# An audio tower with segments of 25 layer-1 positions, two sample quads turned in one pass, and re-ordered slots

**Trace summary.** The page is one execution under the profiler, slowest core; times in us unless marked ns, Lnnn a source line. Parts: engine busy times, 40 slices in busy tenths (PEclk is TensorE's granted clock), DMA queues, the critical chain, the costliest instruction groups (busy, mean ns, idle before and its releaser), DMA issues.

```text
span 579.7 us, 11208 instructions
## 1 busy us (share of the span) xinstructions
PE 549.2 (95%) x4191; PEld 517.1 (89%) x4191; DVE 318.1 (55%) x751; ACT 316.5 (55%) x499; POOL 264.4 (46%) x297
## 2 busy tenths in 40 slices
PE   6899999999999999999999999999999996899995
PEld 5697999989999999999999989989898975789995
DVE  4666465565567666856574666554654443612231
ACT  1566666747665675558455846574554423344440
POOL 4674394693248426732754294324423030133443
PEclk9999999999999999999999999999999996799999
DMA  6191000792000000000000000000000069051110
GB/s 178 42 329 41 1 1 11 182 211 43 2 1 11 2 6 1 1 7 1 2 0 7 1 1 2 6 1 1 6 2 5 3 174 223 19 158 38 49 38 11
DMA packets 17519, 26.35 MB, mean 45 GB/s; under 512 B 2172, under 2 KB 13397, under 8 KB 17467
## 3 DMA queue, kind: packets, MB, share of 16 engines
q1 hardware_dynamic: 14155, 15.85, 10.1%
q0 software_dynamic: 3296, 9.78, 7.2%
q10 hardware_dynamic: 16, 0.00, 0.0%
HBM read 17.13 MB, written 9.18 MB: 45 GB/s over the span
## 4 chain that ended last, share of the span: by engine, by line
PE 82%; POOL 7%; DVE 4%; ACT 4%; issue 2%; DMA 1%; SPq 1%; POOLq 0%; DVEq 0%; ACTq 0%
PE ps L759 23%; PE ps L751 9%; PE ps L771 7%; PE ps L748 7%; POOL rstd L597 5%; PE ps L1015 4%; PE ps L824 4%; PE ps L1004 3%; PE ps L1003 3%; PE ps L845 3%; PE ps L815 2%; PE ps L886 2%; PE ps L749 2%; PE ps L753 2%; PE ps L906 2%
## 5 line engine op out<-in xcount | busy, mean ns | idle before, releaser
L603 POOL TENSOR_TENSOR rstd<-ssum,neghalf 128x4 f32<-128x4 f32 (+7 forms) x128 | 116.9, 914 | 194.3 <-DVE ssum L1089 194.1
L759 PE MATMUL ps<-wt,wide 128*128 128x128 f32 (+2 forms) x1248 | 151.0, 275 | 4.6 <-ACT wide L1397 4.6
L1378 ACT ACTIVATE work<-ps 128x512 f32<-128x512 f32 (+7 forms) x128 | 67.2, 525 | 161.3 <-PE ps L753 81.9
L759 PEld LDWEIGHTS ps<-wt,wide 128*128 128x128 f32 (+2 forms) x1248 | 144.2, 184 | 7.5 <-issue 6.2
L1089 DVE TENSOR_REDUCE ssum<-work 128x4 f32<-128x516 f32 (+7 forms) x128 | 76.0, 594 | 69.7 <-ACT work L1378 69.2
L1098 DVE TENSOR_TENSOR work<-ps,rstd 128x512 f32<-128x512 f32 (+7 forms) x128 | 76.2, 595 | 68.5 <-POOL rstd L603 67.8
L1397 ACT ACTIVATE wide<-ps,lncol 128x512 f32<-128x512 f32 (+6 forms) x120 | 109.5, 912 | 5.7 <-PE ps L771 5.3
L597 POOL TENSOR_TENSOR rstd<-var,half 128x10 f32<-128x10 f32 (+2 forms) x39 | 82.9, 2133 | 9.0 <-DVE var L1056 8.4
L1408 ACT ACTIVATE h<-ps,lncol 128x512 f32<-128x512 f32 (+1 forms) x120 | 82.0, 730 | 2.4 <-PE ps L824 2.4
L751 PE MATMUL ps<-wt,h 128*128 128x256 f32 x304 | 74.9, 380 | 0.0
L771 PE MATMUL ps<-ident,work 128*128 128x128 f32 (+2 forms) x424 | 66.2, 270 | 0.5 <-DVE work L1098 0.2
(11 more groups left out here) (227 smaller groups left out, 833.6 us busy)
## 6 DMA issues: line engine op xcount, KB each, us to landing
sorted_tokens<-zero POOLq DMA_DIRECT2D x1, 5886.5 KB, 33.9
W2s<-in_L_ffn_W_dram SPq DMA_DIRECT2D x9, 576.0 KB, 8.7
wide<-in_L_ffn_W_dram SPq DMA_DIRECT2D x8, 576.0 KB
cols<-sorted_tokens SPq DMA_DIRECT2D x13, 96.5 KB, 2.0
xnat<-in_x_dram SPq DMA_DIRECT2D x7, 135.0 KB
wt<-in_L_ffn_b_dram SPq DMA_DIRECT2D x1, 864.0 KB, 4.4
wide<-in_L_tok_conv_w_dram SPq DMA_DIRECT2D x4, 192.0 KB, 3.4
common_sums<-acc POOLq DMA_DIRECT2D x1, 579.0 KB, 5.3
```

What stands on the lines that cost most here:

```text
L603: gp.tensor_tensor(rstd[0:rows, idx, 0:count], ssum[0:rows, idx, 0:count], neghalf[0:rows, 0:count], ALU.pow).then_inc(rstd_done, 1)
L759: last = nc.tensor.matmul(y[0:rows, j * C:(j + 1) * C], h[l - 1][g % 2][:, at:at + rows], wt[:, TAP0[l] + tap, :], start=(tap == 0), stop= ...
L1378: nc.scalar.activation(sq[0:rows, n % 2, 0:CUTS[l][k], 0:C], ybank(n)[0:rows, 0:w].rearrange("p (j c) -> p j c", c=C), ACT.Square).then_in ...
```

**Starting point.**

| what | before |
|---|---|
| TensorE matmul (PE) busy | 549.2 us, 95% of the span, 4191 records |
| TensorE weight load (PEld) busy | 517.1 us, 89% |
| VectorE (DVE) busy | 318.1 us, 55% |
| ScalarE (ACT) busy | 316.5 us, 55% |
| GpSimd (POOL) busy | 264.4 us, 46% |
| chain that ended last | PE 82%, POOL 7%, DVE 4%, ACT 4% |
| layer-0 job, L824 (f32r, 512 columns) | 43.5 us in 120 records |
| xt transposes, L815 | 144 records |
| layer-1 GELU, L1408 | 82.0 us in 120, mean 730 ns |

**Reference program.**

```python
CONVS = [(128, 10, 5)] + [(128, 3, 2)] * 4 + [(128, 2, 2)] * 2      # channels, taps, stride
h = x[:, None, :]                                                  # x: (64, 4000)
for w, g, b, s in zip(conv_ws, ln_gs, ln_bs, strides):
    h = gelu(layernorm_over_channels(conv1d(h, w, s), g, b))       # exact gelu
h = layernorm(swapaxes(h, 1, 2), fln_g, fln_b) @ proj_w + proj_b     # (64, 12, 192)
h = h + attention(layernorm(h), w_qkv, w_proj)                       # 6 heads of 32
h = h + moe(layernorm(h), Ws, bs, W1, b1, W2, b2)                    # expert 0 for all, one more for each token
```

**Patch.** Segments get 25 layer-1 positions in place of 26, so 51 locals and 17 triples in place of 54 and 18, and the last layer-1 chunk of a group has one position in place of two. The turned positions are written to PSUM as planes (by segment parity), and the layer-1 GELU becomes two instructions, one for the even and one for the odd positions. From group 2 on the samples' halves are stored once, and quads 0 and 1, and quads 2 and 3, are turned together: four transposes for two quads. VectorE copies one quad's half to partitions 0 to 63 and the other's to 64 to 127 of their tiles, and a DMA from SBUF to SBUF fills the other 64 partitions of each; the tiles go from two to three. For the last group of tokens the attention mask is put into PSUM by matmuls, and the copy of the probabilities is shared with ScalarE. The slots, the places of the token steps and the banks of the jobs behind the last slot are re-ordered. HEAD, LAST, DRAIN and the five lists of places change in the same manner as BODY, and the preparation of the taps follows the new layout; these are left out here.

```diff
-LEN1 = 26
-ROWS_OF = [P, P, P, 120, 104, 104, 104]
-LOCALS = 2 * LEN1 + 2
+LEN1 = 25
+ROWS_OF = [P, P, 124, 116, 100, 100, 104]
+LOCALS = 2 * LEN1 + 1
 STEP = 5 * 2 * LEN1
 K0 = CONVS[0][0]
 SEEN = STEP + K0
 BAND = 24
-TILE_AT = (0, 5 * BAND, 150)
+TILE_AT = (0, 5 * BAND, 5 * (LOCALS - BAND))
 XW = TILE_AT[2] + P
 Z_PARTS = ((0, BAND), (BAND, LOCALS))
-CUTS = [None, (4, 4, 4, 4, 4, 4, 2), (4, 3, 3, 3), (4, 3), (4,), (2,), (1,)]
-ODD = [None, 1664, 840, 424, 216, 104]
-EVEN = [None, 1672, 840, 424, 216, 104]
+CUTS = [None, (4, 4, 4, 4, 4, 4, 1), (4, 3, 3, 3), (4, 3), (4,), (2,), (1,)]
+LENGTH = [None, 1600, 806, 406, 200, 104]
+ODD = [None, 1612, 812, 406, 200, 104]
+EVEN = [None, 1614, 814, 406, 200, 104]
+SPELL = 13
...
+XC = 3
+PAIRED_FROM = 2
+ROW = 3 * K0
...
+def is_pair(g, q):
+    return g >= PAIRED_FROM and q < 4
+def turned_with(g, q):
+    return q // 2 * 2 if is_pair(g, q) else q
+def dup_count(g, q):
+    m = QUADS * g + q
+    return sum(1 for n in range(m % XC, m + 1, XC) if is_pair(n // QUADS, n % QUADS))
...
-    ((4, -2, 0), [('l0', 0, 2, 0)], []),
-    ((2, -1, 1), [('l0', 0, 2, 1), ('l0', 0, 2, 2)], []),
-    ((2, -1, 2), [('raw', 1), ('xt', 0, 3)], []),
-    ((2, -1, 0), [('l0', 0, 3, 0), ('l0', 0, 3, 1)], []),
-    ((5, -2, 0), [('l0', 0, 3, 2)], []),
-    ((2, -1, 3), [('z', 1, 0), ('z', 1, 1)], [('pow', 1, 0), ('pow', 1, 1)]),
-    ((1, 0, 2), [('xt', 0, 4)], [('pow', 1, 2)]),
-    ((6, -2, 0), [('l0', 0, 4, 0), ('l0', 0, 4, 1)], [('pow', 1, 3)]),
-    ((1, 0, 4), [('l0', 0, 4, 2)], [('pow', 1, 4), ('xs', 1, 0)]),
-    ((1, 0, 3), [('xt', 1, 0)], [('xs', 1, 1)]),
-    ((3, -1, 0), [('l0', 1, 0, 1), ('l0', 1, 0, 0)], []),
-    ((3, -1, 1), [('l0', 1, 0, 2), ('xt', 1, 1)], []),
-    ((1, 0, 5), [('l0', 1, 1, 1), ('l0', 1, 1, 0)], []),
-    ((1, 0, 6), [('l0', 1, 1, 2)], []),
+    ((4, -2, 0), [('l0', 0, 2, 1)], []),
+    ((2, -1, 1), [('l0', 0, 2, 0)], []),
+    ((2, -1, 0), [('l0', 0, 2, 2)], []),
+    ((2, -1, 2), [('l0', 0, 3, 0), ('raw', 1)], []),
+    ((5, -2, 0), [('l0', 0, 3, 2), ('l0', 0, 3, 1)], []),
+    ((2, -1, 3), [('z', 1, 0), ('xt', 0, 4)], [('pow', 1, 1), ('pow', 1, 0)]),
+    ((1, 0, 2), [('z', 1, 1)], []),
+    ((6, -2, 0), [('l0', 0, 4, 0)], [('pow', 1, 2)]),
+    ((1, 0, 4), [('l0', 0, 4, 1), ('l0', 0, 4, 2)], [('pow', 1, 3), ('pow', 1, 4), ('xs', 1, 0)]),
+    ((1, 0, 3), [('xt', 1, 0)], []),
+    ((3, -1, 0), [], [('xs', 1, 1)]),
+    ((3, -1, 1), [('l0', 1, 0, 1), ('l0', 1, 0, 0)], []),
+    ((1, 0, 5), [('l0', 1, 0, 2), ('l0', 1, 1, 1)], []),
+    ((1, 0, 6), [('l0', 1, 1, 0), ('l0', 1, 1, 2)], []),
...
-BANK = [4 + n % 4 if n < HEAD_JOBS else 4 + n % 2 for n in range(len(JOBS))]
+BANK = [4 + n % 4 if n < HEAD_JOBS else 4 + n % 2 if n < len(JOBS) - len(AFTER) else 4 + n % 2 if n % 4 < 2 else n % 2
+        for n in range(len(JOBS))]
...
-        xhl = sb("xhl", [P, LOCALS, 4 * K0])
-        xhl5 = xhl[:, :, :].rearrange("p l (d s k) -> p l d s k", d=2, s=2)
-        cols = sb("cols", [P, 8 * P])
-        xcol = [cols[:, b * 4 * P:(b + 1) * 4 * P].bitcast(F32R) for b in range(2)]
+        xhl = sb("xhl", [P, TRIPLES * P])
+        cols = sb("cols", [P, XC * 4 * P])
+        xcol = [cols[:, b * 4 * P:(b + 1) * 4 * P].bitcast(F32R) for b in range(XC)]
...
+            def other_copies(g, q):
+                m = QUADS * g + q
+                up, low = xcol[m % XC].bitcast(F32), xcol[(m + 1) % XC].bitcast(F32)
+                sp.wait_ge(s_upper, 2 * (g - PAIRED_FROM) + q // 2 + 1)
+                sp.dma_start(up[64:P, :], up[0:64, :]).then_inc(s_dup[m % XC], 16)
+                sp.wait_ge(j_dve, DVE_TO[JOB[("xt", g, q)] + 1])
+                sp.dma_start(low[0:64, :], low[64:P, :]).then_inc(s_dup[(m + 1) % XC], 16)
+            for g in range(NT):
+                if g >= PAIRED_FROM:
+                    other_copies(g, 0)
+                if g + XB < NT:
+                    sp.wait_ge(s_scaled, scales_before(g + 1))
+                    load_x(g + XB)
+                if g == 0:
                     for e in range(NE):
                         sp.dma_start(W2s[:, e, :, :], a["L0_ffn_W2"][e].rearrange("(f p) d -> p f d", p=P)).then_inc(s_w2, 16)
+                if g >= PAIRED_FROM:
+                    other_copies(g, 2)
...
-                    last = nc.tensor.transpose(tr[:, j * rows:(j + 1) * rows],
-                                               xh[0:rows, n % 2, j * C:(j + 1) * C], ident[0:rows, 0:rows])
+                    to = tr[:, j * rows:(j + 1) * rows]
+                    if l == 1:
+                        i, d = divmod(j, 2)
+                        at = tr[:, d * P + i * 64:d * P + i * 64 + 1]
+                        to = bass.AP(at.tensor, at.offset, [at.ap[0], [1, P // 2], [P if d else 3 * P, 2]])
+                    last = nc.tensor.transpose(to, xh[0:rows, n % 2, j * C:(j + 1) * C], ident[0:rows, 0:rows])
...
-                pe.wait_ge(s_parts, scales_before(g) + scaled_for(g, q))
+                pe.wait_ge(s_parts, scales_before(g) + scaled_for(g, q + 1 if is_pair(g, q) else q))
                 for i in range(min(4, TRIPLES - 4 * q)):
-                    tri = 4 * q + i
-                    src = xhl[:, 3 * tri:3 * tri + 3, :].rearrange("p l k -> p (l k)")
-                    last = nc.tensor.transpose(o[0:12 * K0, i * P:(i + 1) * P], src, ident[:, :])
+                    at = P * (4 * q + i) if g < PAIRED_FROM else 4 * P * (q // 2) + P * i
+                    src = xhl[:, at:at + P]
+                    last = nc.tensor.transpose(o[:, i * P:(i + 1) * P], src, ident[:, :])
...
+                if is_pair(g, q):
+                    pe.wait_ge(s_dup[(QUADS * g + q) % XC], 16 * dup_count(g, q))
+                pe.wait_ge(j_dve, DVE_TO[JOB[("xt", g, turned_with(g, q))] + 1])
                 pe.wait_ge(s_w0t, 1)
                 w = P * min(4, TRIPLES - 4 * q)
-                nc.tensor.matmul(o[:, 0:w], w0t[:, j, :], xcol[q % 2][0:12 * K0, 0:w],
+                nc.tensor.matmul(o[:, 0:w], w0t[:, j, :], xcol[(QUADS * g + q) % XC][:, 0:w],
...
+                        for half in range(2):
+                            nc.tensor.matmul(ps[0:M, half, 0:3 * M], ident[0:M, 0:M], mask[:, :].unsqueeze(1).to_broadcast([M, 3, M]),
+                                             start=True, stop=False)
...
+            def halves(g, lo, hi):
+                out = []
+                first, last = lo // 3, hi // 3
+                while first < last:
+                    pair = is_pair(g, first // 4)
+                    stop = min(last, first + 8 if pair else TRIPLES)
+                    src = xsc[:, 3 * first:3 * stop, :].rearrange("p l k -> p (l k)")
+                    at = P * first if g < PAIRED_FROM else P * (first // 2) if pair else 8 * P
+                    if pair:
+                        src = src.rearrange("p (d i c) -> p d i c", d=2, c=ROW)
+                        dst = xhl[:, at:at + 4 * P]
+                    else:
+                        src = src.rearrange("p (i c) -> p i c", c=ROW).unsqueeze(1).to_broadcast([P, 2, stop - first, ROW])
+                        dst = xhl[:, at:at + (stop - first) * P]
+                    out.append((src, dst.rearrange("p (i d r) -> p d i r", d=2, r=64)))
+                    first = stop
+                return out
...
-                twice = xsc[:, lo:hi, :].unsqueeze(2).to_broadcast([P, n, 2, K0])
-                nc.vector.tensor_copy(xhl5[:, lo:hi, :, 0, :].bitcast(F32R), twice).then_inc(s_high, 1)
+                parts = halves(g, lo, hi)
+                for src, dst in parts:
+                    last = nc.vector.tensor_copy(dst[:, :, :, 0:ROW].bitcast(F32R), src)
+                last.then_inc(s_high, 1)
                 ve.wait_ge(s_high, k)
-                nc.vector.tensor_tensor(xhl5[:, lo:hi, :, 1, :].bitcast(F32R), twice, xhl5[:, lo:hi, :, 0, :],
-                                        ALU.subtract).then_inc(s_parts, 1)
+                for src, dst in parts:
+                    last = nc.vector.tensor_tensor(dst[:, :, :, ROW:2 * ROW].bitcast(F32R), src, dst[:, :, :, 0:ROW], ALU.subtract)
+                last.then_inc(s_parts, 1)
...
+                _, g, q = job
                 w = P * min(4, TRIPLES - 4 * q)
+                m = QUADS * g + q
                 src = take_job(JOB[job])
-                nc.vector.tensor_copy(xcol[q % 2][0:12 * K0, 0:w], src[0:12 * K0, 0:w]).then_inc(j_dve, 1)
+                last = m + 1 if is_pair(g, q) else m
+                if last >= XC:
+                    ve.wait_ge(j_done, job_at((last - XC) // QUADS, (last - XC) % QUADS) + 1)
+                if is_pair(g, q):
+                    nc.vector.tensor_copy(xcol[m % XC][0:64, 0:w], src[0:64, 0:w]).then_inc(s_upper, 1)
+                    nc.vector.tensor_copy(xcol[last % XC][64:P, 0:w], src[64:P, 0:w]).then_inc(j_dve, 1)
+                else:
+                    nc.vector.tensor_copy(xcol[m % XC][:, 0:w], src[:, 0:w]).then_inc(j_dve, 1)
...
-                if step == "mask":
```

(114 more changed lines are left out.)

86 lines of the change are left out of this document (39 added, 47 removed), and 42 rows, old and new, of the table HEAD.

**Forecast.** TensorE was taken to bound the middle groups, with VectorE, ScalarE and DMA work hidden. 583.2 less 13.9 (TensorE work) and 1.6 (last attention), plus 0.7 (GELU latency), gave about 568.4 us, between 563.0 and 574.5.

**Outcome.** The kernel now needs 3.2% less time.

The changed kernel took 564.87 us (median of 4, 564.41 to 565.21) against 583.39 us before (median of 4, 581.24 to 585.61): ratio 0.968, 95% interval 0.9645 to 0.9719, 18.5 us less. The profiled execution took 564.41 us, with a span of 562.6 us against 579.7.

A forecast was written before the change was run, and what follows sets the result against it.

The forecast's parts named there:

- the mechanism in the middle groups: Middle groups: TensorE, busy 59.36 of 60 us, sets the pace, so work taken off it comes off nearly whole.
- Pairing: Turning two quads together: xt transposes from 18 to 9 in six groups, 17 in two; 56 fewer, 6.2 us.
- Segments: Each group loses two layer-1 matmuls and a turn, 0.76 us (6.1 in all); narrower jobs and turns save 0.2.
- The two-instruction GELU: Longer GELU latency was predicted to add 0.7 us to the time.
- Waits: The re-ordering could leave or remove some small waits; no size was given.
- The head: First two groups: the same per-group savings from shorter segments and narrower jobs were counted as in the other groups.
- each of eight groups gives its share: All groups: shorter segments save 0.76 us each, 6.1 us over eight; narrower jobs 0.2 us each, 1.6 in all.
- The rival: Layer-0 jobs waiting for VectorE's copy, then DMA, stall TensorE 1.5 us at 12 pairs: about 586 us; chance slower 0.03.
- The end: Last attention: two mask additions leave the chain, 0.83 us; shared copy and earlier expert choice may give as much again.

**Why the prediction was right, and which of its terms missed.**

The prediction said 568.4 us with a range of 563.0 to 574.5; 564.9 was measured. The direction and the mechanism in the middle groups held. The saving was 18.5 us, not the 14.8 of the sum, and two terms missed in opposite ways: waits that were given nothing brought 4.5 us from the third group to the seventh, and the saving forecast for the first two groups, 2.1 us, did not come. That the total fell so near is in part luck, since the two offset each other.

**The main cause.** TensorE was full in the middle groups, 59.36 of 60 us at the full granted clock, so each removed piece counted once. Step by step, the distance between the first chunks of two middle groups went from 54.5 us (before) to 53.65 (the new order alone), to 52.8 (shorter segments and last attention too, without pairing) to 51.8 (all): 0.85 us from order, 0.85 from segments, 1.0 from pairing. Over the five groups from the third to the seventh: 267.6, 263.1, 259.2 and 255.0 us, which is 12.6 of the 17.1 us that the span lost.

**Pairing, right.** It was to take 8 transposes at 0.11 us from a group (a ninth goes with the shorter segment), about 0.9 us. Measured: 1.0 us of distance; both together took the transposes from 2.14 to 0.99 us in a group. The kernel without the pairing took 570.35 against 564.87 us, 5.5 us, where 5.3 us were forecast for these 48 transposes and 6.2 for all 56.

**Segments, nearly right.** 0.76 us in a group from layer 1, 0.11 from the eighteenth transpose and 0.2 us from narrower jobs were forecast; 0.85 us between the kernels with and without the shorter segments was measured in the middle groups.

**The two-instruction GELU, too dear.** 0.7 us were subtracted for it. Put alone into the kernel before it cost nothing that shows in the time (ratio 1.0001, 0.998 to 1.002), and the first two groups took 0.3 us longer.

**Waits, mis-sized.** The prediction said that the order might leave or remove small waits and gave them no term. In the kernel before 0.74 us of named waits stood on TensorE in a middle group (mean of two), mainly 0.63 us of the layer-6 convolution for the layer-5 GELU, while the engine was 99% busy. The new order alone removed them: 0.85 us in a group, 4.5 us from the third group to the seventh, 3 us of time by the ratio 0.995 (0.992 to 0.997). The time gained less than the groups, since the same order lost 2.0 us in the second group and its profiled execution some 2.8 us at the start to a low granted clock. Moving a single job did not help (ratio 0.9996): the wait was 0.37 us shorter there and as much appeared at a token step.

**The head, missed.** About 1.1 us was forecast for each of the first two groups; the trace shows 0.06 and -0.01. The step that failed is "each of eight groups gives its share". In the second group the share was made and lost again: the new order alone made it 2.0 us longer (42.5 to 44.5), the shorter segments took 1.0 off (43.5, with the pairing undone), and with the pairing, which turns the third group's first quads there, it was back at 42.5. Two new waits are 1.5 of the 2.0 us, 0.78 us of the layer-3 convolution for the layer-2 GELU and 0.75 us of a layer-0 job for VectorE's copy of the turned quad. The first is still there in the changed kernel (0.83 us). The first group was 28.1 us before and 28.0 in both kernels with shorter segments, so they gave at most 0.1 us there. What holds that group is open. Cutting the layer-1 GELU in two, tried alone, adds 0.14 us there and is no sufficient reason.

**Ahead of the first chunk.** 1.3 us were saved that no term had. 1.0 us of them is TensorE's wait for the first samples, 2.0 us before and 1.0 after. In the kernels with segments of 26 this wait was 1.6 to 2.0 us, in those with 25 it was 0.2 to 1.0; why is open.

**The rival, half right.** The prediction named layer-0 jobs that wait for copies by DMA as the way to a slower kernel, and expected over 5 us of slots to cover them. In a middle group 6.3 us lie between turn and use, and with every copy made twice in a row such a group grew by only 0.3 us, so there the cover is real. For the first pair it is not: 3.9 us lie between, the copy lands at 84.59 us and the first job that needs it starts at 84.68. With the doubled copies the distance around that place grew by 7.2 us, 4.5 of it waits and part of the rest a granted clock of 0.93. The changed kernel pays little for it, since it just fits.

**The end.** 1.6 us were forecast for the last attention: 0.83 for the mask additions and as much again for the shared copy and the earlier choice of expert. The mask's part is shown: its step of 0.83 us is gone from the chain that ended last, and TensorE's wait there for the exponential fell from 3.2 us (before, and with the new order alone) to 2.35. Here the maximum follows the scores directly (start, length, step in the chain of the kernel after):

```profile
464.94 1.20 PE ps L953 x4
466.13 0.02 issue
466.16 0.77 DVE mx L1238
466.92 0.02 issue
466.95 0.77 DVE t L1254
```

In the choice of expert one step of 0.23 us left the chain. The shared copy's part stays open: from the end of the exponential to the product with the values passed 2.15 us with the new order alone, 1.4 with everything but the pairing, and 2.1 in the changed kernel, where some of TensorE's expert matmuls stand in between. Between the first chunk of the last group and the experts 3.1 us were saved in all, and the new order alone saved 2.5 there. Part of what the attention gave was lost behind it by the clock, as the last section shows.

**What to carry to other kernels.**

Where one engine is full, price a removed instruction by the distance between starts and count it once for each group, but check the first groups apart: a new order that gained 0.85 us in each middle group cost the second group 2.0. An engine that is 99% busy may still hold a recurring wait worth as much as a removed layer piece (0.63 us against 0.85 here), and re-ordering by hand has to clear all the places behind it, since a wait that is pushed off one job shows up at the next. When a change with fixed slots is undone or built in parts, look for waits in the part first: with one quad's turn behind two jobs that held both banks, a group took 1.5 us longer, more than the 1.0 us of the feature under test. Before a difference of 1 or 2 us is put down to a change, look at the granted clock of the stretch in both traces.

**What the runs showed of the hardware.**

A busy share hides progress: TensorE's matmuls are busy 95% of the span in both kernels while the changed one takes 3.2% less time. The Trainium skill, "Trainium Kernel Development and Optimization", section on performance expectations, calls matmul busy time a bad metric because matmuls are pipelined; the trace agrees, a 128-column record being 0.275 us long and the next starting after 0.11 us.

The granted clock moved both ends of these kernels by some 2 us in the profiled executions. The Trainium skill, "TensorE: Matmul & The Clock Gate", section on what is actually happening, says that the clock is either 1.2 or 2.4 GHz and that the array's activity sets which. In the stretch behind the last attention, with gaps before it, the changed kernel had a granted clock of 0.72 on average and the kernel without the pairing 1.00 (windows of the two, in this order):

```profile
481.30:492.20 10.90, 10.00 (x50) 9.14 (x51) 7.42 (x34) 4.28 (x9) 0.96 (x1) 0.72 0.20 52
```

```profile
489.60:498.10 8.50, 7.20 (x50) 6.58 (x49) 7.31 (x34) 4.54 (x9) 0.96 (x1) 1.00 0.16 44
```

TensorE does the same 50 records in both, and the first needs 10.9 us where the other needs 8.5. Its first 12 matmuls there took 4.13 us, the other's 2.17. Just before, both had similar gaps (TensorE busy 10.54 of 13.3 us at 0.63, and 10.88 of 13.6 us at 0.62). So the profiled execution without the pairing won back 2.4 us behind the attention. The kernel before stood between them, 9.8 us at 0.83.

At the start it was the other way. The kernel without the pairing ran at 0.58 on average from 16.29 to 24.44 us, and the one with the new order alone at 0.50 from 19.15 to 24.18 us, while the kernel before had 1.00 in its stretch, with waits of the same 0.83 us ahead of it in all three. The first chunk of the one with the new order alone came at 24.18 us in place of 21.96.
